# Loading constants, expert weights and raw context during attention, and a transposed first expert product

**Trace summary.** The page is one execution under the profiler, slowest core; times in us unless marked ns, Lnnn a source line. Parts: engine busy times, 40 slices in busy tenths (PEclk is TensorE's granted clock), DMA queues, the critical chain, the costliest instruction groups (busy, mean ns, idle before and its releaser), DMA issues. The chain is left out here.

```text
span 1030.7 us, 20019 instructions
## 1 busy us (share of the span) xinstructions
PE 898.4 (87%) x5185; PEld 297.0 (29%) x5186; DVE 795.6 (77%) x1174; ACT 635.9 (62%) x1212; POOL 153.5 (15%) x274
## 2 busy tenths in 40 slices
PE   4735899999999999999999999999987487369996
PEld 2410122222222222222222222222214476236664
DVE  6929799999999999999999999999901466636664
ACT  1220488888888888888888888888884011023331
POOL 4650000000000000000000000000000143314444
PEclk9765699999999999999999999999997666579999
DMA  4555132241332522414224133252334842322221
GB/s 112 181 168 177 46 97 78 81 124 56 103 96 62 134 60 87 116 54 122 76 80 126 52 104 94 63 134 55 92 119 132 290 135 89 81 51 74 67 68 33
DMA packets 62173, 102.24 MB, mean 99 GB/s; under 512 B 19915, under 2 KB 40782, under 8 KB 55905
## 3 DMA queue, kind: packets, MB, share of 16 engines
q1 hardware_dynamic: 58752, 95.06, 32.4%
q0 software_dynamic: 2816, 6.32, 1.8%
q10 hardware_dynamic: 576, 0.53, 0.2%
HBM read 76.55 MB, written 25.84 MB: 99 GB/s over the span
## 5 line engine op out<-in xcount | busy, mean ns | idle before, releaser
L542 DVE TENSOR_REDUCE neg_max<-m_ps 128x1 f32<-128x1024 f32 x512 | 601.6, 1219 | 59.9 <-PE m_ps L604 58.8
L578 ACT ACTIVATE probs<-s_ps 128x512 f32<-128x512 f32 x1024 | 553.9, 597 | 137.6 <-PE s_ps L623 132.9
L623 PE MATMUL s_ps<-exp_q,exp_k 75*128 75x512 bf16 x1024 | 311.7, 386 | 3.6 <-ACT probs L578 3.6
L634 PE MATMUL o_ps<-probs,v_sb 128*9 128x512 f32 x2048 | 268.6, 596 | 0.9 <-ACT probs L578 0.7
L604 PE MATMUL m_ps<-max_k,max_q 56*128 56x512 bf16 x1024 | 170.9, 398 | 30.2 <-DVE neg_max L542 16.4
L623 PEld LDWEIGHTS s_ps<-exp_q,exp_k 75*128 75x128 bf16 x1024 | 60.3, 97 | 291.0 <-ACT probs L578 288.9
L517 POOL TENSOR_TENSOR neg_pieces<-neg_t,zero_row 128x32 bf16<-128x32 f32 x32 | 8.1, 252 | 632.3 <-DVE neg_t L548 632.3
L604 PEld LDWEIGHTS m_ps<-max_k,max_q 56*128 56x128 bf16 x1024 | 48.8, 93 | 181.1 <-issue 114.9
L1175 DVE TENSOR_TENSOR pre<-h_ps,b_sb 128x512 f32<-128x512 f32 x40 | 27.7, 692 | 46.6 <-PE h_ps L1229 46.6
L634 PEld LDWEIGHTS o_ps<-probs,v_sb 128*9 128x9 f32 x2048 | 30.4, 88 | 106.4 <-ACT probs L578 90.1
L1208 ACT COPY x_t<-xt_ps 128x128 f32<-128x128 f32 x40 | 10.6, 266 | 72.8 <-PE xt_ps L1237 72.8
(11 more groups left out here) (117 smaller groups left out, 497.7 us busy)
## 6 DMA issues: line engine op xcount, KB each, us to landing
max_q<-q_parts SPq DMA_DIRECT2D x68, 192.0 KB
max_k<-k_parts SPq DMA_DIRECT2D x68, 192.0 KB
exp_q<-q_parts SPq DMA_DIRECT2D x48, 192.0 KB
exp_k<-k_parts SPq DMA_DIRECT2D x48, 192.0 KB
ctx_raw<-ctx_sb SPq DMA_DIRECT2D x32, 256.0 KB, 3.3
raw<-ctx_raw SPq DMA_DIRECT2D x8, 1024.0 KB, 6.3
q_parts<-qk_pieces SPq DMA_DIRECT2D x4, 768.0 KB, 3.6
k_parts<-qk_pieces SPq DMA_DIRECT2D x4, 768.0 KB, 3.6
```

The lines of the kernel that those rows point to most:

```text
L542: nc.vector.tensor_reduce(neg_max[:, hf, col:col + 1], m_ps[u % 2][:], mybir.AxisListType.XY, ALU.max, negate=True).then_inc(m_free, 1)
L578: nc.scalar.activation(probs[t % 2][:, j, :], s_ps[s_bank(par, n)][:], ACT.Exp, scale=QK_SCALE).then_inc(exp_done, 1)
L623: nc.tensor.matmul(s_ps[s_bank(par, n)][:], exp_k[par][0:SCORE_ROWS, j, kc * P:(kc + 1) * P], exp_q[par][0:SCORE_ROWS, j, hf * HALF:(hf + ...
L634: last = nc.tensor.matmul(o_ps[j * QUAD:j * QUAD + VW, :], v_sb[par][:, kc, j, :], probs[t % 2][:, j, :], start=(kc == 0), stop=(kc == TIL ...
```

**Timings so far.**

| what | value |
|---|---|
| time, median of 3 runs (lowest to highest) | 1033.0 us (1032.86 to 1035.11) |
| profiled execution, time / span | 1033.67 us / 1030.7 us |
| busy share of the span | TensorE 87%, VectorE 77%, ScalarE 62%, GpSimd 15% |
| granted TensorE clock, mean | 0.912 |
| attention's last store of context issued | 784.0 us |
| routing, first instruction to the expert stage's first | 786.5 to 907.1 us |
| expert stage | 907.1 to 1030.7 us |
| moved by DMA in the slice of 25.8 us after attention | 290 GB/s |
| moved by DMA in the slices of the expert stage | 33 to 74 GB/s |

**Task.**

```python
x = x + attention(layernorm(x))        # rotary q and k, softmax over 1024 keys, Wo
xn = layernorm(x)
expert_id = argmax(xn @ wr + br)       # 8 experts, one for each row
h = gelu(xn @ w1[e] + b1[e])           # (128 -> 512), e = expert_id of the row
y = h @ w2[e] + b2[e]                  # (512 -> 128)
out = x + y
```

**Change tried.** Three things change together. The constants, w2 and the two biases are loaded after the first iteration of attention, not after its last iteration (constants) or at the start of routing (weights). Four buffers of raw context instead of two are there, and the four halves of batches 0 and 1 are loaded ahead of the last iteration; routing loads batches 2 and 3 alone. The expert stage no longer holds all of w1: each tile loads its expert's w1 (256 KB) into one of 8 buffers; the first product is computed transposed (hidden by rows), in four blocks of 128 by 128, and the turn of the hidden layer on TensorE and its copy on VectorE are dropped. A row and its residual come in one load instead of two.

```diff
-BUFS = 4
+BUFS = 8
+RAWS = 4
...
+        weights = [(w2_sb, w2.rearrange("e (c p) h -> p e c h", p=P)), (b1_sb, b1_t),
+                   (b2_sb, b2.rearrange("(o e) f -> o e f", o=1).to_broadcast([P, E, D]))]
...
             iteration(0, 0)
+            for dst, src in route_inputs:
+                sp.dma_start(dst[:], src).then_inc(route_inputs_in, 16)
+            for dst, src in weights:
+                sp.dma_start(dst[:], src).then_inc(weights_in, 16)
             with sp.Fori(0, NIT // 2 - 1) as pair:
                 iteration(2 * pair + 1, 1)
                 iteration(2 * pair + 2, 0)
 
-            for dst, src in route_inputs:
-                sp.dma_start(dst[:], src).then_inc(route_inputs_in, 16)
-            for h in range(2):
-                sp.wait_ge(ctx_out[h], 16 * (NG + h))
-                load_raw(sp, ctx_raw, 0, h, raw, raw_in)
+            for b in range(RAWS // 2):
+                for h in range(2):
+                    sp.wait_ge(ctx_out[h], 16 * (NG * (b + 1) + h))
+                    load_raw(sp, ctx_raw, b, h, raw[2 * b + h], raw_in[2 * b + h])
             iteration(NIT - 1, 1, last=True)
...
             sp.dma_start(sorted_rows[E * CAP:E * CAP + P, :], spare_sb[:]).then_inc(pads_sent, 16)
-            for dst, src in weights:
-                sp.dma_start(dst[:], src).then_inc(weights_in, 16)
-            with sp.Fori(1, B) as b:
+            for b in range(RAWS // 2, B):
                 for h in range(2):
-
-                    sp.wait_ge(heads_t, 2 * b + h - 1)
-                    load_raw(sp, ctx_raw, b, h, raw, raw_in)
+                    n = (2 * b + h) % RAWS
+                    sp.wait_ge(heads_t, 2 * b + h - RAWS + 1)
+                    load_raw(sp, ctx_raw, b, h, raw[n], raw_in[n])
...
-    UP, TURN, DOWN = 1, 2, 3
+    UP, DOWN = 1, 2
...
-                        sp.wait_ge(xt_done, t - BUFS + 1)
-                    sp.dma_start(row_in[p][:], sorted_rows[bass.ds(first, P), 0:D]).then_inc(in_loaded[p], 16)
...
+                        sp.wait_ge(stored[p], 16 * use)
+                    sp.dma_start(row_in[p][:], sorted_rows[bass.ds(first, P), :]).then_inc(in_loaded[p], 16)
+                    e = expert_of(sp, t)
                     if beyond(t, BUFS):
 
-                        sp.wait_ge(stored[p], 16 * use)
-                    sp.dma_start(row_res[p][:], sorted_rows[bass.ds(first, P), D:ROW]).then_inc(res_loaded[p], 16)
+                        sp.wait_ge(h_ready, t - BUFS + 1)
+                    sp.dma_start(up[p][:], w1[bass.ds(e, 1)].rearrange("o h f -> (o h) f")).then_inc(up_loaded[p], 16)
...
-                    nc.tensor.matmul(h_ps[p % 2][:], x_t[p][:], w1_sb[:, bass.ds(e, 1), :].rearrange("p o f -> p (o f)"),
-                                     start=True, stop=True).then_inc(h_ready, 1)
+                    pe.wait_ge(up_loaded[p], 16 * (use + 1))
+                    for f in range(FC):
+                        last = nc.tensor.matmul(h_ps[p % 2][:, f, :], up[p][:, f * P:(f + 1) * P], x_t[p][:], start=True, stop=True)
+                    last.then_inc(h_ready, 1)
...
-                t, p, use = tile(turn, s, TURN)
-                if exists(turn, t):
-                    pe.wait_ge(hid_ready, t + 1)
-                    if beyond(t, 2):
-
-                        pe.wait_ge(ht_copied, t - 1)
...
-                        last = nc.tensor.transpose(ht_ps[p % 2][:, f, :], hid[p % 2][:, f * P:(f + 1) * P], ident_sb[:])
-                    last.then_inc(ht_ready, 1)
...
-                        last = nc.tensor.matmul(y_ps[p % 2][:, 0:D], hid_t[p % 2][:, f, :],
+                        last = nc.tensor.matmul(y_ps[q % 2][:, 0:D], hid[q % 2][:, f, :],
```

More of the change, by code:

```diff
@@ L56, in s_last_user, with attention_ffn @@
     return (i - 1) * (STEPS * G) + (last + 1)
-def attention_ffn(nc, x, wq_t, wk_t, wv_t, wo_t, rope, ident, wr, br, w1, b1, w2, b2, tie, before, spare, plan, tokens, out):
+def attention_ffn(nc, x, wq_t, wk_t, wv_t, wo_t, rope, ident, wr, br, w1, b1_t, w2, b2, tie, before, spare, plan, tokens, out):
     q_parts = nc.dram_tensor("q_parts", (PIECES, NIT, HD, G, S), BF16).ap()
@@ L81, in attention_ffn @@
                         (sb("plan_sb", [P, E + NSLOT]), plan), (sb("tokens_sb", [P, NTILES], U32), tokens)]
-        raw = [sb(f"raw{p}", [P, NG, HALF]) for p in range(2)]
+        w2_sb = sb("w2_sb", [P, E, FC, D])
+        b1_sb = sb("b1_sb", [P, E, FC])
+        b2_sb = sb("b2_sb", [P, E, D])
+        weights = [(w2_sb, w2.rearrange("e (c p) h -> p e c h", p=P)), (b1_sb, b1_t),
+                   (b2_sb, b2.rearrange("(o e) f -> o e f", o=1).to_broadcast([P, E, D]))]
+        raw = [sb(f"raw{p}", [P, NG, HALF]) for p in range(RAWS)]
         route_inputs_in = ctx.enter_context(nc.semaphore("route_inputs_in"))
-        raw_in = [ctx.enter_context(nc.semaphore(f"raw_in{p}")) for p in range(2)]
+        raw_in = [ctx.enter_context(nc.semaphore(f"raw_in{p}")) for p in range(RAWS)]
+        weights_in = ctx.enter_context(nc.semaphore("expert_weights_in"))
         with ExitStack() as of_attention:
@@ L102, in attention_ffn @@
             attend(nc, *stacks, v_sb, max_in, exp_in, parts_out, v_out, q_parts, k_parts, v_ones, shift_rows, ctx_raw,
[L103 to L113, removed]
+                   raw, raw_in, route_inputs, route_inputs_in, weights, weights_in)
+        route(nc, x_all, ident_sb, ctx_raw, raw, raw_in, [tile for tile, _ in route_inputs], sorted_rows, row0, expert)
+        expert_ffn(nc, ident_sb, w1, w2_sb, b1_sb, b2_sb, sorted_rows, row0, expert, out)
 PARTS = 16
@@ L395, in attend @@
 def attend(nc, max_q, max_k, exp_q, exp_k, v_sb, max_in, exp_in, parts_out, v_out, q_parts, k_parts, v_ones, shift_rows,
-           ctx_raw, raw, raw_in, route_inputs, route_inputs_in):
+           ctx_raw, raw, raw_in, route_inputs, route_inputs_in, weights, weights_in):
     with ExitStack() as ctx:
@@ L492, in _ @@
                 iteration(2 * pair + 2, 0)
-            for dst, src in route_inputs:
-                sp.dma_start(dst[:], src).then_inc(route_inputs_in, 16)
-            for h in range(2):
-                sp.wait_ge(ctx_out[h], 16 * (NG + h))
-                load_raw(sp, ctx_raw, 0, h, raw, raw_in)
+            for b in range(RAWS // 2):
+                for h in range(2):
+                    sp.wait_ge(ctx_out[h], 16 * (NG * (b + 1) + h))
+                    load_raw(sp, ctx_raw, b, h, raw[2 * b + h], raw_in[2 * b + h])
             iteration(NIT - 1, 1, last=True)
             sp.wait_ge(route_inputs_in, 16 * len(route_inputs))
-            for h in range(2):
-                sp.wait_ge(raw_in[h], 16)
+            sp.wait_ge(weights_in, 16 * len(weights))
+            for loaded in raw_in:
+                sp.wait_ge(loaded, 16)
             sp.wait_ge(max_in[0], MAX_LOAD * (NIT // 2 + 1))
@@ L667, in load_raw, with route @@
     halves = ctx_raw.rearrange("(b g h) p s -> b h p g s", b=B, h=2)
-    sp.dma_start(raw[h][:], halves[bass.ds(b, 1), h].rearrange("o p g s -> (o p) g s")).then_inc(raw_in[h], 16)
-def route(nc, x_all, ident_sb, ctx_raw, raw, raw_in, constants, sorted_rows, weights, row0_out, expert_out):
+    sp.dma_start(raw[:], halves[bass.ds(b, 1), h].rearrange("o p g s -> (o p) g s")).then_inc(raw_in, 16)
+def route(nc, x_all, ident_sb, ctx_raw, raw, raw_in, constants, sorted_rows, row0_out, expert_out):
     with ExitStack() as ctx:
@@ L729, in route @@
         count_ps = r_ps[:, 2 * BT * E:2 * BT * E + E]
-        weights_in = sem("weights_in")
         gate_set = sem("gate_set3")
@@ L773, in _ @@
             sp.dma_start(sorted_rows[E * CAP:E * CAP + P, :], spare_sb[:]).then_inc(pads_sent, 16)
-            for dst, src in weights:
-                sp.dma_start(dst[:], src).then_inc(weights_in, 16)
-            with sp.Fori(1, B) as b:
+            for b in range(RAWS // 2, B):
                 for h in range(2):
-                    sp.wait_ge(heads_t, 2 * b + h - 1)
-                    load_raw(sp, ctx_raw, b, h, raw, raw_in)
+                    n = (2 * b + h) % RAWS
+                    sp.wait_ge(heads_t, 2 * b + h - RAWS + 1)
+                    load_raw(sp, ctx_raw, b, h, raw[n], raw_in[n])
             send_spare(sp, range(0, E, 2))
             sp.wait_ge(pads_sent, 16 * (E + 1))
-            sp.wait_ge(weights_in, 16 * len(weights))
         @block.gpsimd
@@ L968, in turn_heads @@
                 k = 2 * b + h
-                pe.wait_ge(raw_in[h], 16 * (b + 1))
-                if not (isinstance(b, int) and k == 0):
+                n = k % RAWS
+                pe.wait_ge(raw_in[n], 16 * (k // RAWS + 1))
+                if k > 0:
                     pe.wait_ge(mixed_ready, k)
@@ L974, in turn_heads @@
                     for g in range(NG):
-                        last = nc.tensor.transpose(ct_ps[:, c * NG + g, :], raw[h][:, g, c * P:(c + 1) * P], ident_sb[:])
+                        last = nc.tensor.transpose(ct_ps[:, c * NG + g, :], raw[n][:, g, c * P:(c + 1) * P], ident_sb[:])
```

(80 more changed lines are left out.)

**Predicted.** The prediction took TensorE to pace the expert stage, with GpSimd close. From 1033 us it took 21 for the expert stage and 10 for routing, and gave back 4 for attention's queued loads: 1006 us, range 995 to 1020.

**After the run.** The edit saved 1.1% of the run time.

The kernel takes 1022.62 us (median of 4 runs, 1018.92 to 1025.92) where it took 1033.32 us (4 runs): a ratio of 0.9892, 95% interval 0.9856 to 0.9928, or 10.7 us less.

A forecast was written before the change was run, and what follows sets the result against it.

The forecast's parts named there:

- The weights after iteration 0: Attention: the weights loaded after iteration 0 may cost 1 us, as the raws queued ahead of the last shift store do.
- The expert stage's pace: Expert stage: TensorE's tile falls from 2.74 to about 2.15 us; forty tiles give 24 us, counted as -21 us.
- GpSimd's store just below: Expert stage: GpSimd's store, with idle time and gate, needs some 1.7 to 2.0 us a tile, just below TensorE's pace.
- The transfers fit: Expert stage: about 460 KB a tile, 213 GB/s at the forecast pace, should fit, as the page shows up to 290 GB/s.
- The strongest way to slower: Expert stage: transfers reach only 134 GB/s, a tile takes 3.4 us, the kernel about 1053 us; slower given 0.05.
- Routing: Routing: TensorE's 9.9 us wait for batch 1's first raw, behind 6.5 MB of weights, goes: -10 us.
- The four raws ahead of the last iteration's shift: Attention's last iteration: four raws instead of two queue ahead of the shift store, so the scores stall about 3 us.

**Why the prediction was wrong.**

1006 us was forecast, 995 to 1020; 1022.62 was measured. The direction was right, but the 27 us of gain became 10.7. The main cause of the measured outcome: the change saves 14.0 us in the expert stage and 7.9 us in routing, and gives back 11.3 us in attention, all three read from the two traces (no run changed routing alone). SyncE, which issues the loads and plain stores in one queue, limits both ends: the loads put behind attention's iteration 0 delay the shift rows (the maxima on their way through DRAM, which the next scores wait for), and the expert stage now runs at SyncE's pace. With the early loads issued in a stretch where SyncE was idle the kernel took 1013.54 us; with SyncE freed from reading the expert's number (weights of the wrong expert) 1011.76 us; with both 1002.08 us.

- **The weights after iteration 0: the step that failed most.** It was said that they "may cost 1 us likewise", as the raws (raw context loaded for routing) of the last iteration do, with no working of their own. They cost about 11 us: of attention's 11.3, the last iteration has 0.35. Two things were left out. SyncE needs its own time to issue eleven loads: it reached the store of the shift rows 8.0 us later (one load alone, of the transposed bias, held it for 5.37 us), and the queue added 3.2 us. And SyncE had a further row of loads to issue behind that, so the next iteration's shift was late as well: TensorE waited 2.17 and 3.08 us. After each wait its matmuls ran at half clock for a while (two score matmuls in 1.04 and 1.03 instead of 0.61 us), which lost another 1.6 and 3.7 us. With the same loads issued some 30 us earlier, where SyncE mostly waited anyway, the stretch from iteration 0's second store of context to attention's last store took 624.6 us in two runs, against 632.5 to 635.4 in three with the loads behind iteration 0, and 624.1 before the change.

  For the queue's share: a store of shift rows issued behind the loads was read back 6.3 us later, instead of 3.1. The Trainium skill, "DMA: Bandwidth & Descriptors", section "Queues, rings and completion order", says that each DMA engine takes the descriptors of a ring in ring order; these two numbers agree with it.

- **The expert stage's pace: the second step that failed.** It was taken to be TensorE's, about 2.15 us a tile, with GpSimd's store just below; worth 24 us, entered as 21. (Its own terms, 2.74 - 0.44 - 0.23, make 2.07.) It became SyncE's, 2.40 us, worth 14.0 us. TensorE's own number held: with SyncE freed from reading the expert's number, GpSimd's stores followed each other at 2.10 us and TensorE was busy for 70.2 of 72 us. SyncE's own instructions had no term in the sum. Per tile it reads two numbers (0.27 us each, with address work behind), and issues two loads (0.33 us each); only 0.66 of its 2.40 us are the issuing of loads. The trace before had it: two loads, from one row load to the next, took 2.42 us there too, hidden behind TensorE's 2.74.

- **The transfers fit, as was said.** 460 KB a tile were held against the 290 GB/s that the profile's page shows before. With half of w1 left out the kernel took 1021.12 us, within the spread of the changed kernel; with SyncE freed from reading the expert's number the stage moved 217 GB/s. The strongest way to slower, transfers at 134 GB/s, did not come up.

- **Routing: the mechanism was right, the size a little off.** 10 us was forecast. TensorE's wait of 9.9 us for the first raw of batch 1 is gone, and routing is 7.9 us shorter. This wait was worth less than its length: while TensorE waited, VectorE finished work of the half before, and the step with the wait lasted 19.1 us (804.41 to 823.55, from one rank matmul to the next) against 10.9 of the next (823.55 to 834.40), 8.2 more.

- **The four raws ahead of the last iteration's shift: forecast 3 us, measured 0.62 us of waiting.** The shift did come back later, 13.9 us after the first raw was issued instead of 9.0, but the first raw left 3.7 us sooner after the store of context, as the constants no longer stood ahead of it. The last iteration, from store to store, took 37.6 us instead of 37.3.

The sum with measured terms, -14.0 - 7.9 + 11.3 = -10.6 us, meets the medians' -10.7. That it does so within 0.1 us is luck: each term comes from one execution on either side, and attention's alone was 8.5 to 11.3 us in three.

**What to carry to other kernels.**

An engine that only issues transfers has a pace of its own: before raising the pace of the others, take the distance from one load to the next in its queue (here 2.42 us a tile, of which 0.66 is issuing), and not the bytes alone. Here the place of the loads in a single queue, and not their bytes, made the difference (624.6 against 635.4 us): look for the stretch in which the issuing engine waits anyway, and check what stands behind it there, with what follows a late load in the next iteration. A short wait on TensorE in a stretch that it paces can cost more than its length (here 10.6 us for 5.25 us of waits), as the clock came back later than the work; it did not do so each time (last section).

The Trainium skill, "Perfetto Trace Analysis", section "DMA Optimizations", says that balancing transfers over the engines that can issue them may help where the bottleneck is the generation of descriptors. No run here shows what that would bring in the expert stage, where issuing is 0.66 of the 2.40 us.

**What was not expected of the hardware.**

The start of attention, with the same instructions in both kernels, differed by 4 us through TensorE's clock: two steps took 4.7 us each in the one execution where the other's took 2.6. The busy time and granted clock of TensorE from 122 to 125 us (us, busy us, clock, DMA share, GB/s), before:

```profile
122.00:125.00 3.00, 3.00 (x18) 1.00 0.47 156
```

and after:

```profile
122.00:125.00 3.00, 3.00 (x14) 0.50 0.48 158
```

In both, TensorE had been without a pause since 113.7 or 113.4 us and had taken short steps with idle time between them before; the full clock of 2.4 GHz came at about 119.8 us in one execution and 128.9 in the other, and the profiles of the four further kernels that were timed lie between, or at the latter. As the one trace of the kernel before has the earliest, it is not shown that this is chance alone. The Trainium skill, "TensorE: Matmul & The Clock Gate", section "Part 1: The HAM clock gate", says that the same kernel has more or fewer slow matmuls from run to run; these executions agree. This difference may also be a part of the spread of the runs, 7.0 us in four of the changed kernel and 5.4 us in seven of the kernel before; that was not traced.

The two waits of 2.17 and 3.08 us, in a stretch where TensorE was otherwise always busy, were each followed by matmuls at the half clock. Two more kernels, with the early loads in the same place, had a pair of waits there. Where SyncE does not read the expert's number, a wait of 1.63 us was followed by the half clock, which lost 4.3 us, and one of 1.34 us was not; where half of w1 is loaded, one of 5.47 us was, which lost 2.6 us, and one of 1.53 us was not. So the loss does not grow with the wait; what decides it stays open.
